# Experts: weighting the first layer's result and summing the experts on TensorE

### What does this kernel compute?

```python
def _moe(tokens, router_w, w1, b1, w2, b2):
    logits = tokens.astype(jnp.float32) @ router_w.astype(jnp.float32).T
    probs = jax.nn.softmax(logits, axis=-1)
    rw, re = jax.lax.top_k(probs, TOP_K)
    rw = rw / jnp.maximum(rw.sum(-1, keepdims=True), 1e-12)
    combine = jnp.zeros((N, E), tokens.dtype).at[jnp.arange(N)[:, None], re].set(rw)
    out = tokens
    for e in range(E):
        h = jax.nn.gelu(tokens @ w1[e] + b1[e], approximate=False)
        y = h @ w2[e] + b2[e]
        out = out + combine[:, e:e + 1] * y
    return out
```

### Which lines change?

The weights of a token now multiply the result of the first layer, so that the second layer's products of all experts add up in PSUM, and no sum over experts is left for VectorE. To bring the weights to the layout of the hidden units, the 8 weights of each token (as a high and a low fp32r part, 16 columns) are transposed on TensorE, copied by ScalarE, and spread over the 128 partitions of a pair by an fp32r product with a constant (`spread_shares`). VectorE multiplies the spread weights in PSUM by the gelu's result (`scale`). The second layer then has 64 columns: per token tile one product for the biases and four for the pairs (`bias`, `weigh`).

The first layer becomes two fp32r products in place of one in fp32: tokens are kept as a high and a low part on 128 partitions, and the first layer's weights likewise, prepared by GpSimd in the stage before. Its bias goes into the gelu. The weights of the two chosen experts come from a tanh of half the distance of the logits in place of softmax and division. The number of `warm_up` products in the stage goes from 8 to 48.

```diff
-                "router": sb("e_router", [D, EXPERTS]),
-                "w1": sb("e_w1", [D + 1, EXPERTS * D]),
-                "w2": sb("e_w2", [P, EXPERTS // 2, 2, D]),
-                "b2rows": sb("e_b2rows", [D + 1, EXPERTS * D], BF16),
-                "one": sb("e_one", [D + 1, P], BF16),
+                "router": sb("e_router", [P, EXPERTS]),
+                "w1": sb("e_w1", [P, EXPERTS * D]),
+                "w1high": sb("e_w1high", [P, EXPERTS * D], F32R),
+                "w1low": sb("e_w1low", [P, EXPERTS * D], F32R),
+                "b1": sb("e_b1", [P, EXPERTS // 2]),
+                "w2": sb("e_w2", [P, EXPERTS // 2, D]),
+                "b2": sb("e_b2", [2 * EXPERTS, D]),
+                "pick": sb("e_pick", [2 * EXPERTS, EXPERTS // 2, P]),
+                "pickr": sb("e_pickr", [2 * EXPERTS, EXPERTS // 2, P], F32R),
...
-            tail = k["tail"]
-            pool.wait_ge(tail["loaded"], TAIL_LOADS * 16)
-            ch.add(nc.gpsimd.tensor_tensor(tail["w2"][:], bcast(ssm["w2in"][:].unsqueeze(2), [P, EXPERTS // 2, 2, D]),
-                                           bcast(tail["vmask"][:].unsqueeze(1).unsqueeze(3), [P, EXPERTS // 2, 2, D]), ALU.mult))
...
+            pool.wait_ge(k["tail"]["loaded"], TAIL_LOADS * 16)
...
-            pool.wait_ge(b2_in, 16)
-            G.memset(k["tail"]["one"][:], 1.0).then_inc(ones, 1)
-            pool.wait_ge(ones, B + 2)
-            G.memset(k["tail"]["b2rows"][:], 0.0).then_inc(ones, 1)
-            pool.wait_ge(ones, B + 3)
-            split_biases(nc, k["tail"]["b2rows"], b2, b2left, b2low, Chain(pool, biased))
+            tail, ch = k["tail"], Chain(pool, prepared)
+            ch.add(G.tensor_copy(tail["pickr"][:], tail["pick"][:]))
+            ch.link(G.tensor_copy(tail["w1high"][:], tail["w1"][:]))
+            ch.add(G.tensor_tensor(tail["w1low"][:], tail["w1"][:], tail["w1high"][:].bitcast(F32), ALU.subtract))
...
-    XT, LG, HID, OUT = bank[0:2], bank[2], bank[3:5], bank[5:7]
+    XT, LG, HID, OUT = bank[0:2], bank[2], bank[3:5], bank[5]
+    LAST = (bank[6], bank[3], bank[4], bank[7])
+    COMBT, COMB = (bank[7], bank[2]), bank[0:2]
     E, PAIRS = EXPERTS, EXPERTS // 2
+    NEVER, TAKEN = 3.4e38, -3e38
...
-                sp.wait_ge(added, g + 1)
+                sp.wait_ge(added, TT * (g + 1))
...
             def route(g):
 
-                pe.wait_ge(xs_ready, g + 1)
+                pe.wait_ge(xs_low, g + 1)
                 for x in range(TT):
-                    last = T.matmul(LG[:, (g * TT + x) * E:(g * TT + x + 1) * E], xs[0:D, g, x * P:(x + 1) * P], router[:],
+                    last = T.matmul(LG[:, (g * TT + x) * E:(g * TT + x + 1) * E], xs[:, g, x * P:(x + 1) * P].bitcast(F32), router[:],
                                     start=True, stop=True)
                 last.then_inc(routed, 1)
 
             def hidden(i):
 
                 g, p = i // PAIRS, i % PAIRS
-                if i == 0:
-                    pe.wait_ge(ones, 1)
                 if i >= 2:
                     pe.wait_ge(gelued, i - 1)
-                T.matmul(HID[i % 2][:], w1[:, p * P:(p + 1) * P], xs[:, g, :], start=True, stop=True).then_inc(hid_ready, 1)
-
-            def output(x):
-
-                g = x // TT
-                if x % TT == 0:
-                    pe.wait_ge(gelued, PAIRS * (g + 1))
-                if x >= 2:
-                    pe.wait_ge(out_used, x - 1)
+                T.matmul(HID[i % 2][:], w1high[:, p * P:(p + 1) * P], xs[:, g, :], start=True, stop=False)
+                T.matmul(HID[i % 2][:], w1low[:, p * P:(p + 1) * P], xs[:, g, :], start=False, stop=True).then_inc(hid_ready, 1)
+
+            def turn_shares(g):
+
+                pe.wait_ge(combined, g + 1)
+                for x in range(TT):
+                    last = T.transpose(COMBT[g][0:2 * E, x * P:(x + 1) * P], comb[:, g * TT + x].rearrange("p a e -> p (a e)"), ident[:])
+                last.then_inc(comb_turned, 1)
+
+            def spread_shares(i):
+
+                g, p = i // PAIRS, i % PAIRS
+                if p == 0:
+                    pe.wait_ge(rows_ready, g + 1)
+                if i >= 2:
+                    pe.wait_ge(scaled_ready, i - 1)
+                else:
+                    pe.wait_ge(xs_low, B)
+                T.matmul(COMB[i % 2][:], pick[:, p, :], rows_t[:, g, :], start=True, stop=True).then_inc(spread, 1)
+
+            def bias(to, g, x):
+
+                T.matmul(to, rows_t[:, g, x * P:(x + 1) * P].bitcast(F32), b2[:], start=True, stop=False)
+
+            def weigh(to, g, x, p):
+
+                return T.matmul(to, scaled[:, g, p, x * P:(x + 1) * P], w2[:, p, :], start=False, stop=(p == PAIRS - 1))
+
+            def outputs_first():
+
+                pe.wait_ge(scaled_ready, PAIRS)
+                for x in range(TT):
+                    to = OUT[:, x * D:(x + 1) * D]
+                    bias(to, 0, x)
+                    for p in range(PAIRS):
+                        last = weigh(to, 0, x, p)
+                last.then_inc(out_ready, 1)
+
+            def outputs_last():
+
+                pe.wait_ge(gelued, B * PAIRS)
+                pe.wait_ge(rows_ready, B)
+                for x in range(TT):
+                    bias(LAST[x][:, 0:D], 1, x)
                 for p in range(PAIRS):
-                    s = slice(p * P, (p + 1) * P)
-                    T.matmul(OUT[x % 2][:, s], one[:], b2rows[:, s], start=True, stop=False)
-                    last = T.matmul(OUT[x % 2][:, s], hid[:, g, p, x % TT * P:(x % TT + 1) * P],
-                                    w2[:, p].rearrange("p a d -> p (a d)"), start=False, stop=True)
-                last.then_inc(out_ready, 1)
+                    pe.wait_ge(scaled_ready, PAIRS + p + 1)
+                    for x in range(TT):
+                        last = weigh(LAST[x][:, 0:D], 1, x, p)
+                        if p == PAIRS - 1:
+                            last.then_inc(out_ready, 1)
 
             for g in range(B):
                 turn_in(g)
-            warm_up(nc, k, 4)
+            warm_up(nc, k, 8)
             for g in range(B):
                 route(g)
-            warm_up(nc, k, 4)
             for i in range(PAIRS):
+                warm_up(nc, k, 6, out=6)
                 hidden(i)
-            for x in range(NT):
-                if x + TT < NT:
-                    hidden(x + PAIRS)
-                output(x)
+            pe.wait_ge(apart_ready, 1)
+            warm_up(nc, k, 12, out=6)
+            for g in range(B):
+                turn_shares(g)
+            warm_up(nc, k, 4, out=6)
+            for p in range(2):
+                spread_shares(p)
+            hidden(PAIRS)
+            spread_shares(2)
+            hidden(PAIRS + 1)
+            spread_shares(3)
+            for p in range(2, PAIRS):
+                hidden(PAIRS + p)
+                spread_shares(PAIRS + p - 2)
+            outputs_first()
+            for p in range(2, PAIRS):
+                spread_shares(PAIRS + p)
+            outputs_last()
 
         @block.scalar
         def _(act):
             A = nc.scalar
+
+            def gelu(i):
+
+                act.wait_ge(hid_ready, i + 1)
+                A.activation(hid[:, i // PAIRS, i % PAIRS, :], HID[i % 2][:], ACT.Gelu, bias=b1[:, i % PAIRS:i % PAIRS + 1]).then_inc(gelued, 1)
+
+            def copy_rows(g):
+
+                act.wait_ge(comb_turned, g + 1)
+                A.activation(rows_t[:, g, :], COMBT[g][0:2 * E, :], ACT.Copy).then_inc(rows_ready, 1)
+
             for g in range(B):
                 act.wait_ge(turned, g + 1)
-                A.activation(xs[0:D, g, :], XT[g][0:D, :], ACT.Copy).then_inc(xs_ready, 1)
-            act.wait_ge(lowered, 1)
-            A.activation(ex[:], low[:], ACT.Exp).then_inc(exped, 1)
-            for i in range(B * PAIRS):
-                act.wait_ge(hid_ready, i + 1)
-                A.activation(hid[:, i // PAIRS, i % PAIRS, :], HID[i % 2][:], ACT.Gelu).then_inc(gelued, 1)
+                A.activation(xs[0:D, g, :], XT[g][0:D, :], ACT.Copy).then_inc(xs_high, 1)
+            for i in range(2):
+                gelu(i)
+            act.wait_ge(apart_ready, 1)
+            A.activation(side[:], apart[:], ACT.Tanh).then_inc(sided, 1)
+            for i in range(2, PAIRS):
+                gelu(i)
+            for g in range(B):
+                copy_rows(g)
+            for i in range(PAIRS, B * PAIRS):
+                gelu(i)
 
         @block.gpsimd
         def _(pool):
             G = nc.gpsimd
-            G.memset(xs[D:D + 1], 1.0).then_inc(ones, 1)
-            pool.wait_ge(ones, 1)
-
             G.tensor_tensor(h[:], h[:], k["normal"][:], ALU.add).then_inc(skipped, 1)
 
         @block.vector
@@ -1991,52 +2033,61 @@
             V = nc.vector
             ch = Chain(e, dve)
 
+            def low_tokens(g):
+
+                e.wait_ge(xs_high, g + 1)
```

(120 more changed lines are left out.)

### What did one profiled run look like?

The page is one execution under the profiler, slowest core; times in us unless marked ns, Lnnn a source line. Parts: engine busy times, 40 slices in busy tenths (PEclk is TensorE's granted clock), DMA queues, the critical chain, the costliest instruction groups (busy, mean ns, idle before and its releaser), DMA issues. The chain is left out here.

```text
span 821.3 us, 14471 instructions; the slowest of 8 cores (813.6 to 821.3 us)
## 1 busy us (share of the span) xinstructions
PE 772.5 (94%) x4192; PEld 538.3 (66%) x4192; DVE 706.3 (86%) x2019; ACT 662.8 (81%) x1348; POOL 600.0 (73%) x696
## 2 busy tenths in 40 slices
PE   7887689999999999999999999999999999998886
PEld 6846446666676767676767676767676767676565
DVE  6876589998999999999999999999999997756546
ACT  7522589998898999998989998989899999975541
POOL 1630598888888989888888888888888888873510
PEclk9789699999999999999999999999999999999989
DMA  8200000020002000200020002000200000000000
GB/s 211 106 0 2 1 0 1 1 89 16 1 1 87 17 1 2 103 2 1 2 103 1 2 1 103 1 1 2 102 2 1 2 1 1 1 0 1 2 1 14
DMA packets 4520, 20.23 MB, mean 25 GB/s; under 512 B 2207, under 2 KB 2790, under 8 KB 3386
## 3 DMA queue, kind: packets, MB, share of 16 engines
q1 hardware_dynamic: 4442, 19.30, 7.0%
HBM read 19.04 MB, written 0.26 MB: 23 GB/s over the span
## 5 line engine op out<-in xcount | busy, mean ns | idle before, releaser
L979 POOL TENSOR_TENSOR k_wlow<-k_w,k_whigh 128x512 fp32r<-128x512 f32 x384 | 494.4, 1309 | 85.8 <-ACT k_whigh L1256 85.7
L1445 DVE SCALAR_TENSOR_TENSOR k_w<-bank,k_ew 128x512 f32<-128x512 f32 x512 | 344.9, 678 | 23.6 <-PE bank L1065 13.9
L1252 ACT ACTIVATE k_ew<-bank 128x512 f32<-128x512 f32 x512 | 298.8, 597 | 9.7 <-PE bank L1034 7.5
L1256 ACT ACTIVATE k_whigh<-k_w 128x512 fp32r<-128x512 f32 x384 | 242.5, 632 | 44.7 <-DVE k_w L1445 42.1
L1057 PE MATMUL bank<-k_whigh,k_thigh 128*128 128x512 f32 x384 | 216.0, 562 | 4.0 <-ACT k_kvs L1268 3.6
L1034 PE MATMUL bank<-k_pieces,k_sel 128*128 128x512 f16 x512 | 198.8, 389 | 9.6 <-DVE k_w L1445 8.4
L1065 PE MATMUL bank<-k_wlow,k_thigh 128*128 128x512 f32 x384 | 154.8, 403 | 0.2 <-POOL k_wlow L979 0.2
L1062 PE MATMUL bank<-k_whigh,k_tlow 128*128 128x512 f32 x384 | 154.3, 402 | 0.0
L1060 PE MATMUL bank<-k_w,k_table 128*128 128x512 f32 x256 | 133.3, 602 | 0.0
L1034 PEld LDWEIGHTS bank<-k_pieces,k_sel 128*128 128x128 f16 x512 | 54.0, 106 | 95.2 <-issue 45.9
L1057 PEld LDWEIGHTS bank<-k_whigh,k_thigh 128*128 128x128 f32 x384 | 74.8, 195 | 26.3 <-issue 16.2
(11 more groups left out here) (302 smaller groups left out, 1131.2 us busy)
## 6 DMA issues: line engine op xcount, KB each, us to landing
k_table<-in_table SPq DMA_DIRECT2D x8, 2048.0 KB, 8.8
k_sel<-in_pair_sel SPq DMA_DIRECT2D x1, 512.0 KB
wtab<-in_w_tables SPq DMA_DIRECT2D x1, 288.0 KB, 2.9
bxcx<-in_ssm_bc SPq DMA_DIRECT2D x1, 256.0 KB, 3.0
wk<-in_wq_pk_keys SPq DMA_DIRECT2D x1, 256.0 KB, 6.7
out<-h SPq DMA_DIRECT2D x2, 128.0 KB, 2.0
e_w<-in_w SPq DMA_DIRECT2D x1, 130.0 KB
wq<-in_wq SPq DMA_DIRECT2D x1, 128.0 KB
```

The lines of the kernel that those rows point to most:

```text
L979: G.tensor_tensor(wlow[:, r, :], wt[:, r, :], whigh[:, r, :].bitcast(F32), ALU.subtract).then_inc(s["wlow"], 1)
L1252: A.activation(ew[:, g % 4, :], Z[g % 4][:], ACT.Exp).then_inc(s["exp"], 1)
L1256: A.activation(whigh[:, g % RING, :], wt[:, g % RING, :], ACT.Copy).then_inc(s["whigh"], 1)
L1445: V.scalar_tensor_tensor(wt[:, g % RING, :], Z[g % 4][:], -SHIFT, ew[:, g % 4, :], ALU.is_ge, ALU.mult).then_inc(s["weight"], 1)
```

### What were the times without the change?

| | |
|---|---|
| time, median of 2 | 822.37 us (821.19 to 823.55) |
| profiled execution, time | 823.13 us |
| its span, slowest core (7) | 821.3 us |
| spans of the 8 cores | 813.6 to 821.3 us |
| mean granted TensorE clock of the cores | 0.964 to 0.982 |
| busy on core 7 | PE 94%, DVE 86%, ACT 81%, POOL 73% |

### What was expected?

TensorE's order in the experts was taken as the bound: from 792.25 us to 807.7, first outputs 811.3, second twenty products done 821.0, addition and store 823.7 against 821.3. Predicted 824.8 us, range 821.0 to 828.5.

### Did it help?

New time over old: 1.0126, so slower.

The changed kernel takes 832.27 us (median of 11 runs), the kernel before 823.77 us beside it (median of 10); the ratio is 1.0126, with a 95% interval of 1.0106 to 1.0147: slower by about 10 us. The ratio leaves out the slow runs, in which a kernel takes over 1.5% longer than in its fastest run, one of the 11 and four of the 10; the others have medians of 832.1 and 821.9 us. The forecast was 824.8 us.

The account below looks back on a forecast made before the run.

Parts of the forecast that it names:

- VectorE's tail of 10.2 us: End of the experts before the change: VectorE alone multiplies and sums per token tile, 808.69 to 818.92 us; the change removes it.
- TensorE's own order the path: In the experts after the change: TensorE's sequence from 792.25 us sets the time, reaching 821.0 us before last addition and store.
- the first spread of the weights: In the experts: fillers, routing, first-layer products and transposes on TensorE end at 807.7 us, then the spreads begin.
- a clock that falls while TensorE waits for VectorE's multiplies: Slow-side risk in the experts: granted clock falls to half during these waits, adding up to 9 us; no separate chance given.
- The wait from the first spread to the first output: In the experts after 807.7 us: two spreads, then VectorE paces four multiplies of 0.69 us; first outputs near 811.3 us.
- the first twenty 64-column products: First half of the second layer on TensorE: 0.225 us each, 4.6 us together, from 811.3 to 815.9 us.
- the 40 added fillers: On TensorE's path in the experts: 8.9 us alone, nearly all that the removed VectorE tail returns.

### Why was the prediction wrong?

- **The direction held, and the path in the main.** The prediction said that the change removes VectorE's tail of 10.2 us and makes TensorE's own order the path, so that the kernel gets a little slower. In the trace the whole stage of the experts is one chain on TensorE, and the first spread of the weights comes 16.3 us after the first transpose, forecast 16.5. Only the stretch behind that spread, which VectorE was to pace, went otherwise (below).

- **The step that failed is the clock.** The sum priced every product at full clock, and so put the stage at 30.1 us from first transpose to last addition; on the slowest core it took 37.2. The main cause is that TensorE's clock halves under the 64-column products of the second layer. In the trace the granted clock goes from 1.00 to 0.50 (2.4 to 1.2 GHz) 1.7 to 4.7 us after the first 64-column product and does not come back: the second twenty of these products take 8.6 us where 4.7 us is what they take at full clock even with 128 columns. Counted over the stage that is some 5.0 us on the slowest core (0.55 in the first twenty, 0.5 in two spreads, 4.0 in the second twenty), and some 2 us more on the other cores, where the fall came earlier. With every one of these products computing 128 columns in place of 64, the second half unused, the clock stayed at 1.00 and the kernel took 825.5 us in place of 832.3.

- **The prediction had the fall among its risks, but from the wrong cause.** It named a clock that falls while TensorE waits for VectorE's multiplies, for up to 9 us. It did not fall there: the rounds of spreads and first layer, in which these multiplies run, went at 1.00 in the changed kernel and in every variant traced. With 24 more fillers (products of 128 columns that nobody reads) between those rounds and the second layer the clock held through both and fell 3.4 us after the first 64-column product, on the slowest core. The Trainium skill, "TensorE: Matmul & The Clock Gate", section "HAM oscillation — how this bites in real kernels", describes waits between groups of matmuls that re-throttle the engine. The fall here came without such a wait: TensorE's records leave no gap at it, and the rounds, whose weight loads pause for 0.2 to 0.4 us at a time, kept the clock.

- **Two terms of the sum were too small.** The wait from the first spread to the first output was put at 3.6 us, by VectorE's 0.69 us a multiply; it took 5.0 us, since a round on TensorE takes 1.09 us: 0.43 us for a spread, 0.43 and 0.23 us for the two first-layer products, where two such products in a row took 0.23 us each among the fillers. VectorE then waited 0.4 us for the spread before each of its later multiplies in the rounds. That is 1.4 us more than forecast. And the first twenty 64-column products were put at 0.225 us each, half of a pair seen in the memory stage; at full clock a tile of five takes 1.39 us, 0.28 us each, and without the fall the twenty would have been 0.8 us above the forecast. With the 5.0 us of the clock these two terms make up the 7.1 us.

- **The fillers were seen as a price, and were one.** The prediction counted 8.9 us for the 40 added fillers, nearly what the removed tail gives back. Taking them out brought the first spread 7.1 us forward (9.2 us after the first transpose in place of 16.3; of the other 1.8 us, 1.0 is TensorE waiting for ScalarE and VectorE), and the kernel to 825.3 us. In that trace they protected nothing: without them the clock stayed at 1.00 until the 64-column products ran.

- **The ledger of the stage**, first transpose to last addition: 27.7 to 28.1 us before; 25.7 to 26.1 with the change but 128 columns and no added fillers, so the new scheme run this way saves 2.0 us; about 7 us more with the fillers (32.7 to 33.1); 4 to 7 us more with 64 columns and the lower clock (37.2 to 39.6). That adds up to 9 to 12 us by core, around the 10 us of the measured outcome, and the two causes, the clock in thin products, which the forecast lacked, and the fillers on the path, which it had, share it. The whole times bear out each cause alone (ratios 1.0032 and 1.0017 against 1.0126). With both removed the ratio was 0.9992 (0.9954 to 1.0031), so a gain of the whole kernel is not shown, although the stage is shorter; four of its ten runs took 826 us, each with one core 4 us or more behind the others at a lower granted clock, and why stays open. Whether the 64 columns alone or the 16-row bias products among them bring the fall was not separated, as both were doubled together.

### What carries over to other kernels?

When a change replaces wide products by narrow ones, look at the granted clock in the stretch that they fill, not at TensorE's busy share, which was full at either level; and try the narrow product with its columns doubled, which cost 0.02 us a product here. Fillers in the path of the engine that ends last have to be paid like work: take them out, and leave them in only if the clock then falls. Price a short product from the same shape in the same order, not from a pair in another stage.

### What was not expected of the hardware?

The granted clock fell from 1.00 to 0.50 while TensorE was busy in 2.00 of each 2.00 us, with nothing but 64-column fp32 products running, each behind its own loads of 128 columns. It did not come back in the 11 us that such products went on, with two spreads of 512 columns among them. Products of 128 columns cost 0.30 us each in place of 0.28 at full clock (1.50 and 1.39 us for five), and kept it. The Trainium skill, "Perfetto Trace Analysis", section "Identifying the Most-Contended Engine", calls matmul busy time a bad measure of how near TensorE is to its peak. The trace agrees: the busy share is 100% at either clock.
